# Two halves of a four-layer model as a pipeline: the L1 attention stage and the L3 tile layer merged slot by slot

**Profile.** One profiled execution on the slowest core, in us unless ns is written; L12 is line 12 of the kernel. 1 busy time (PEld: TensorE's weight loads), 2 busy tenths in 40 slices (PEclk: granted clock), 3 DMA queues, 4 the chain that ended last, 5 costly groups with the idle time before them and its releaser, 6 DMA issues.

```text
span 3891.5 us, 53406 instructions
## 1 busy us (share of the span) xinstructions
PE 2887.8 (74%) x21072; PEld 1979.8 (51%) x21128; DVE 1760.5 (45%) x4611; ACT 1191.9 (31%) x2074; POOL 486.4 (12%) x484
## 2 busy tenths in 40 slices
PE   4565667386587976868878789598786886879768
PEld 3453444384255644634645456256554553556446
DVE  3525453533754154265533533744235247542442
ACT  2125453021431324333223233431223224313242
POOL 0261110061310001021100000301000003100000
PEclk9687889598797898988868889697798997868989
DMA  3240001150010000101000001010000010100001
GB/s 106 97 114 6 11 5 35 47 167 11 0 45 2 1 1 1 40 1 44 2 1 1 1 1 40 1 44 2 1 1 1 1 40 0 45 1 1 1 1 39
DMA packets 48604, 92.88 MB, mean 24 GB/s; under 512 B 4161, under 2 KB 36929, under 8 KB 46273
## 3 DMA queue, kind: packets, MB, share of 16 engines
q1 hardware_dynamic: 37104, 80.74, 5.8%
q0 software_dynamic: 11264, 8.92, 1.5%
HBM read 78.90 MB, written 12.32 MB: 23 GB/s over the span
## 4 chain that ended last, share of the span: by engine, by line
PE 56%; DVE 19%; ACT 8%; DMA 6%; issue 5%; POOL 3%; SPq 1%; POOLq 1%; DVEq 1%; ACTq 0%; another core or an unknown queue 0%
PE bank L366 10%; PE bank L353 10%; PE bank L311 3%; DMA between<-x_out 3%; PE bank L355 2%; DVE arena L983 2%; DMA between<-arena,route_index 2%; POOL between L1846 2%; PE bank L2106 1%; PE bank L314 1%; PE bank L2836 1%; ACT arena L919 1%; ACT arena L1317 1%; PE bank L1228 1%; PE bank L2800 1%
## 5 line engine op out<-in xcount | busy, mean ns | idle before, releaser
L366 PEld LDWEIGHTS bank<-weights_page,arena 128*128 128x128 f32 x3200 | 418.8, 192 | 202.7 <-issue 167.8
L366 PE MATMUL bank<-weights_page,arena 128*128 128x128 f32 x3200 | 425.1, 277 | 10.0 <-DVE arena L410 5.4
L353 PE MATMUL bank<-nT,weights_page 128*128 128x512 f32 x800 | 425.9, 617 | 0.0
L311 PE MATMUL bank<-ident_bf 128*128 128x256 bf16 x1440 | 243.3, 347 | 201.7 <-SPq L115 181.4
L302 POOL TENSOR_TENSOR arena<-arena,weights_sb 128x4 f32<-128x4 f32 x64 | 64.7, 1010 | 2413.1 <-DVE arena L288 1853.9
L311 PEld LDWEIGHTS bank<-ident_bf 128*128 128x128 bf16 x1440 | 173.9, 124 | 264.6 <-issue 212.8
L532 DVE SCALAR_TENSOR_TENSOR x_res<-bank,arena,x_res 128x128 f32<-128x128 f32 x512 | 143.6, 343 | 349.5 <-PE bank L366 349.5
L390 ACT ACTIVATE arena<-bank,weights_sb 128x512 f32<-128x512 f32 x288 | 197.8, 687 | 287.6 <-PE bank L353 286.9
L892 PE MATMUL bank<-arena,weights_sb 128*128 128x512 f32 x128 | 111.4, 967 | 135.0 <-DVE arena L993 135.0
L320 ACT COPY nT<-bank 128x512 f32<-128x512 f32 x60 | 35.2, 586 | 552.8 <-PE bank L314 552.8
L410 DVE SCALAR_TENSOR_TENSOR arena<-bank,weights_page,arena 128x512 f32<-128x512 f32 x128 | 96.1, 750 | 170.3 <-ACT arena L395 154.5
(11 more groups left out here) (529 smaller groups left out, 5646.5 us busy)
## 6 DMA issues: line engine op xcount, KB each, us to landing
arena<-L_experts SPq DMA_DIRECT2D x32, 768.0 KB, 4.5
weights_page<-weights_L3f SPq DMA_DIRECT2D x16, 1024.0 KB, 7.8
weights_page<-weights_L1f SPq DMA_DIRECT2D x20, 788.0 KB, 6.6
x_next<-between SPq DMA_DIRECT2D x18, 256.0 KB, 2.9
weights_sb<-weights_resident SPq DMA_DIRECT2D x7, 609.5 KB, 7.9
between<-x_out SPq DMA_DIRECT2D x12, 256.0 KB, 2.4
n_and_scores<-arena SPq DMA_DIRECT2D x8, 288.0 KB, 2.4
weights_page<-weights_first SPq DMA_DIRECT2D x3, 727.5 KB, 9.8
```

What stands on the lines that cost most here:

```text
L311: nc.tensor.matmul(bank[:, 0:2 * P], k.identb[:, 0:P], k.identb[:, 0:2 * P], start=True, stop=True)
L353: ins = nc.tensor.matmul(k.bank[u % 2][:, :], self.first(u), self.src[:, :], start=True, stop=True)
L366: ins = nc.tensor.matmul(out, self.h[u % 2][:, t * P:(t + 1) * P], self.down(u), start=(i == 0 and t == 0), stop=last and not self.extra, ...
```

**Timings so far.**

| | before |
|---|---|
| median of 3 runs | 3907.36 us (3882.57 to 3911.58) |
| the profiled execution: its time, its span | 3893.32 us, 3891.5 us |
| granted TensorE clock, mean | 0.835 |
| TensorE matmul busy | 2887.8 us (74%) |
| VectorE busy | 1760.5 us (45%) |
| ScalarE busy | 1191.9 us (31%) |
| GpSimd busy | 486.4 us (12%) |
| chain that ended last | PE 56%, DVE 19%, ACT 8%, DMA 6% |

**Reference program.**

```python
# L1 attention: a selective scan over 16 states per channel
u = silu(causal_conv4(norm(x)));  dt = softplus(W_dt @ low_rank(n) + b_dt)
for n in range(16):                       # independent states
    a = exp(A[:, n] * dt)                 # decay
    h[t] = a[t] * h[t-1] + drive(a, u, dt)[t]
    y += C[n, t] * h[t] / ...
x = x + ((y + D * u) * silu(z)) @ W_out

# L3 ffn ("tile layer"): a small attention, then 8 experts, dense, of 4 tiles each
n = norm(x); x1 = n + attention(n; Wq, Wk, Wv, Wo);  x = x + 0.5 * x1
p = softmax(x1 @ Wg + bg)
x = x + 0.5 * sum_e p[e] * (relu(x1 @ W1[e] + b1[e]) @ W2[e] + b2[e])
```

**Patch.** The four groups become a pipeline of two halves: `first_half` (L1 and L2) of one group and `second_half` (L3) of the group before it. Group 0's first half and group 3's second half stand alone; the loop between them runs three times. In it, L1 attention of group g+1 and the first L3 ffn of group g form one stage, `Beside`. Both are now generators, and on each engine their parts are put down in turn: first a part of the L3 ffn ("back"), then one of L1 attention ("fore"). The L3 ffn works there in four of the eight PSUM banks and in an arena region, n, nT and semaphores of its own. The other stages stay whole. The page keeps the L3 weights; L1 ffn loads its weights in each of its stages, in four blocks of four units, with two buffers.

```diff
+class Beside:
+    def __init__(self, fore, back, lead):
+        self.fore, self.back, self.lead = fore, back, lead
+    def merge(self, fore, back):
+        n = 0
+        while True:
+            for _ in range(self.lead[n] if n < len(self.lead) else 1):
+                next(back, None)
+            n += 1
+            try:
+                next(fore)
+            except StopIteration:
+                break
+        for _ in back:
+            pass
...
 class L1Ffn:
...
+        self.block = [mem(self.BLOCK * self.UNIT) for _ in range(2)]
...
+    def arrives(self, pe, u):
+        if u % self.BLOCK == 0:
+            c = u // self.BLOCK
+            pe.wait_ge(self.k.sem(f"block_in{c % 2}"), 16 * (c // 2 + 1))
...
     def sync(self, sp):
-        pass
+        n = self.BLOCK * self.UNIT
+        for c in range(16 // self.BLOCK):
+            if c >= 2:
+                sp.wait_ge(self.k.sem("down_done"), self.BLOCK * (c - 1))
+            sp.dma_start(self.block[c % 2], self.weights[:, c * n:(c + 1) * n])\
+                .then_inc(self.k.sem(f"block_in{c % 2}"), 16)
...
 class L3Ffn:
...
         self.router.tensor(pe)
-        self.mlp.tensor(pe, {1: self.router.tensor_bias})
+        yield
+        pe.wait_ge(k.sem("logits_shifted"), 1)
+
+        yield from self.mlp.tensor_units(pe, {1: self.router.tensor_bias, 3: self.bias_taken})
...
 class L1Attn:
...
         pe.wait_ge(k.sem("C_parts"), 3)
-        for n in range(self.N + 1):
-            if n < self.N:
+        pe.wait_ge(k.sem("z_silu"), 1)
+        for step in range(self.STEPS):
+            n = step - 1
+            if 0 <= n < self.N:
                 if n >= 2:
                     pe.wait_ge(k.sem("hc"), n - 1)
-                nc.tensor.matmul(b[5 + n % 2][:, :], k.selb[:, n * P:(n + 1) * P], self.parts,
+                nc.tensor.matmul(b[n % 2][:, :], k.selb[:, n * P:(n + 1) * P], self.parts,
                                  start=True, stop=True).then_inc(k.sem("C_row"), 1)
-            if n >= 1:
-                pe.wait_ge(k.sem("hc"), n)
-                nc.tensor.matmul(b[4][:, :], k.w("ident"), self.hc[(n - 1) % 2], start=(n == 1), stop=(n == self.N),
+            yield
+            n = step - 3
+            if 0 <= n < self.N:
+                pe.wait_ge(k.sem("hc"), n + 1)
+                nc.tensor.matmul(b[2][:, :], k.w("ident"), self.hc[n % 2], start=(n == 0), stop=(n == self.N - 1),
                                  skip_group_check=True).then_inc(k.sem("y_sum"), 1)
+            yield
...
+    STEPS = N + 3
...
+        first_half = [l1_ffn, Alone(l1_attn), l1_ffn, l2_ffn, project, delta, mix, l2_ffn]
+        second_half = [Alone(l3_ffn)] + middle + [Alone(l3_ffn)]
+        both = [l1_ffn, Beside(l1_attn, l3_ffn, (1, 1, 2, 1, 2)), l1_ffn, l2_ffn] + middle + \
+            [project, delta, mix, l2_ffn, Alone(l3_ffn)]
```

More of the change, by code:

```diff
@@ L37 @@
 NB = GT // SEQ
-ARENA = 18176
+ARENA = 20800
+BESIDE_AT = 15488
 PAGE = 8192
@@ L122, in end, with __init__, own, sem @@
             if name in self.own:
-                self.own[name].n = 0
+                self.own[name].n = self.own_beside[name].n = 0
+class View:
+    def __init__(self, kit, x, beside):
+        self.kit, self.nc, self.ctx, self.x, self.beside = kit, kit.nc, kit.ctx, x, beside
+        self.identb, self.maskb, self.selb = kit.identb, kit.maskb, kit.selb
+        if beside:
+            self.n, self.nT, self.arena = kit.n_beside, kit.nT_beside, kit.arena[:, BESIDE_AT:]
+            self.bank = [kit.bank[i] for i in (4, 5, 6, 7, 6, 7, 6, 7)]
+        else:
+            self.n, self.nT, self.arena, self.bank = kit.n, kit.nT, kit.arena, kit.bank
+    @property
+    def own(self):
+        return self.kit.own_beside if self.beside else self.kit.own
+    def sem(self, name):
+        return self.kit.sem("beside_" + name if self.beside else name)
+    def w(self, name):
+        return self.kit.w(name)
+    def row(self, name, a, b, lo=0, hi=None):
+        return self.kit.row(name, a, b, lo, hi)
+class Beside:
[13 more added lines that the diff above has]
+            pass
+    def tensor(self, pe):
+        self.merge(self.fore.tensor(pe), self.back.tensor(pe))
+    def scalar(self, act):
+        self.merge(self.fore.scalar(act), self.back.scalar(act))
+    def vector(self, dve):
+        self.merge(self.fore.vector(dve), self.back.vector(dve))
+    def gpsimd(self, pool):
+        self.merge(self.fore.gpsimd(pool), self.back.gpsimd(pool))
+    def sync(self, sp):
+        pass
+class Alone:
+    def __init__(self, stage):
+        self.stage = stage
+    def tensor(self, pe):
+        for _ in self.stage.tensor(pe):
+            pass
+    def scalar(self, act):
+        for _ in self.stage.scalar(act):
+            pass
+    def vector(self, dve):
+        for _ in self.stage.vector(dve):
+            pass
+    def gpsimd(self, pool):
+        for _ in self.stage.gpsimd(pool):
+            pass
+    def sync(self, sp):
+        pass
 class Stream:
@@ L177, in swap, with hand_on, last @@
             self.load(eng, g + 2)
+    def hand_on(self, eng, name, g, store):
+        k = self.k
+        if name == "sp":
+            if store:
+                eng.wait_ge(k.out_done, 16)
+                eng.sem_clear(range(k.out_done.num, k.out_done.num + 1))
+                eng.sem_inc(k.sem("out_free"), 1)
+            eng.wait_ge(k.next_in, 16)
+            eng.sem_clear(range(k.next_in.num, k.next_in.num + 1))
+            eng.sem_inc(k.sem("next_here"), 1)
+        elif name == "dve":
+            own = k.own["dve"]
+            if store:
+                eng.wait_ge(k.sem("out_free"), 1)
+                own.step(k.nc.vector.tensor_copy(k.x_out[:, :, :], k.x_second[:, :, :]))
+            own.step(k.nc.vector.tensor_copy(k.x_second[:, :, :], k.x[:, :, :]))
+            eng.wait_ge(k.sem("next_here"), 1)
+            k.nc.vector.tensor_copy(k.x[:, :, :], k.x_next[:, :, :])
+        k.end(eng, name)
+        if name == "sp":
+            if store:
+                eng.dma_start(self.dst[:, bass.ds(g, 1)].rearrange("p o t d -> p (o t) d"), k.x_out[:, :, :])\
+                    .then_inc(k.out_done, 16)
+            self.load(eng, g + 3)
+    def last(self, eng, name, g):
+        k = self.k
+        if name == "sp":
+            eng.wait_ge(k.out_done, 16)
+            eng.sem_clear(range(k.out_done.num, k.out_done.num + 1))
+            eng.dma_start(self.dst[:, g:g + 1].rearrange("p o t d -> p (o t) d"), k.x_second[:, :, :])\
+                .then_inc(k.out_done, 16)
     def finish(self, eng, name):
@@ L336, in __init__ @@
         self.bias1, self.bias2, self.use, self.extra, self.tag = bias1, bias2, use, extra, tag
-        self.a = [mem(GT) for _ in range(2)]
+        self.arrives = arrives
+        self.a = [mem(GT) for _ in range(2 if kind != "plain" else 0)]
         self.h = [mem(GT) for _ in range(2)]
@@ L347, in tensor, with scalar, vector, tensor_units @@
     def tensor(self, pe, aside={}):
+        for _ in self.tensor_units(pe, aside):
+            pass
+    def scalar(self, act, aside={}):
+        for _ in self.scalar_units(act, aside):
+            pass
+    def vector(self, dve, aside={}):
+        for _ in self.vector_units(dve, aside):
+            pass
+    def tensor_units(self, pe, aside={}):
         k, nc = self.k, self.k.nc
         def up(u):
+            if self.arrives:
+                self.arrives(pe, u)
             if u >= 2:
@@ L537, with __init__, part @@
 class L1Ffn:
-    def __init__(self, kit):
-        self.k = kit
+    UNIT, BLOCK = 3 * P, 4
+    def __init__(self, kit, weights):
+        self.k, self.weights = kit, weights
         mem = Arena(kit)
+        self.block = [mem(self.BLOCK * self.UNIT) for _ in range(2)]
+        def part(u, i):
+            at = u % self.BLOCK * self.UNIT + i * P
+            return self.block[u // self.BLOCK % 2][:, at:at + P]
         self.norm = Norm(kit, mem, kit.x, 1e-5)
@@ L545, in __init__ @@
         self.mlp = Mlp(kit, mem, kit.nT, 16, 2, "gated", ACT.Silu,
-                       first=lambda u: kit.row("L1f_gate", u * P, (u + 1) * P),
-                       second=lambda u: kit.row("L1f_up", u * P, (u + 1) * P),
-                       down=lambda u: kit.row("L1f_down", u * D, (u + 1) * D),
+                       first=lambda u: part(u, 0), second=lambda u: part(u, 1), down=lambda u: part(u, 2),
                        bias1=lambda u: kit.row("L1f_gate_b", u, u + 1),
-                       bias2=lambda u: kit.row("L1f_up_b", u, u + 1), use=self.router.use)
+                       bias2=lambda u: kit.row("L1f_up_b", u, u + 1), use=self.router.use, arrives=self.arrives)
+    def arrives(self, pe, u):
+        if u % self.BLOCK == 0:
+            c = u // self.BLOCK
+            pe.wait_ge(self.k.sem(f"block_in{c % 2}"), 16 * (c // 2 + 1))
     def tensor(self, pe):
@@ L681, in __init__ @@
         self.pT = mem(NB, 2, SEQ)
-        self.router = Router(kit, mem, kit.nT, "L3f_", False, 0.5)
```

(160 more changed lines are left out.)

78 lines of the change are left out of this document (54 added, 24 removed).

**Estimate beforehand.** TensorE was taken to bound the merged unit part, and fixed-order chains the first part. Three stages of 50 + 80 + 12 = 142 us gain 96 us: 3907 - 96 + 12 = 3823 us, likely between 3760 and 3885.

**Effect.** New time over old: 0.9711, so faster.

| | before | after |
|---|---|---|
| median | 3895.79 us (4 runs) | 3782.7 us (4 runs, 3779.11 to 3790.12) |
| ratio after / before | | 0.9711, 95% interval 0.9662 to 0.9759 |
| the profiled execution: span | 3891.5 us | 3782.3 us |
| granted TensorE clock, mean | 0.835 | 0.841 |
| TensorE matmul busy | 2887.8 us | 2845.6 us |

The kernel became 113 us faster. Nearly the same work is done: TensorE's busy time falls by 1.5%, the others by under 1% (GpSimd's, 486.4 to 460.9 us, excepted). What went is time in which one engine worked and another stood.

The account below looks back on a forecast made before the run.

Parts of the forecast that it names:

- The overlap: Three merged stages: attention limited by VectorE beside a tile layer limited by TensorE, 142 us instead of 174.4, gain 32 us each.
- Which engine bounds the merged steps: Merged unit part: TensorE needs some 4.75 us a step, above VectorE's 3.3 plus its tile-layer share, with few waits.
- The unit part's length: Merged stage's unit part: sixteen steps are 76 us, with 4 for the router's bias, so 80 us.
- The part behind the last unit: End of each merged stage: two steps that only drain, and the output, take 12 us.
- The first part: Merged stage before unit 0, which needs the router behind softplus: about 50 us instead of 27.9 + 32.5.
- The way to a slower kernel: Merged stages: TensorE waits keep its clock near 0.68, steps 8 us, about 3980 us; slower by over 1%, chance 0.05.
- What is given back: Eight L1 expert layers load weights in blocks within the stage: 1 to 2 us each, 12 in all.

**Why the prediction was right, and where its sizes were off.**

The forecast was 3823 us within 3760 to 3885, faster by over 1% with a chance of 0.85; measured were 3782.7 us, a gain of 113 us against a kernel of 3895.8 where 84 had been forecast. The overlap came as forecast. The sizes missed on both sides: each merged stage gained 44 us and not 32, and some 20 us were given back and not 12. The two misses partly cancel, which is luck.

**The main cause.** Three times, an attention stage limited by VectorE and a tile layer limited by TensorE were laid over each other: 174 us of two stages became 130.4 us. With both left as separate stages in the same pipeline the kernel took 3919.1 us, 136 us more than merged and 0.5% more than before the change. With both in one stage but one behind the other on each engine it took 3917.9 us. So the rest of the change (the pipeline, the new loading of weights, the saved barrier), taken together, brought no gain.

**A part that was not said: TensorE's own time fell.** Its busy time over the two stages went from 128.0 to 109.7 us. The attention stage's matmuls ran at a granted clock of 0.70 and 0.68 when it stood alone, and in the scan's part between the tile layer's units at 0.98. The merged stage still has 20.7 us in which TensorE is idle; with 128.0 us of work it would have taken some 149 us, an estimate from these two numbers. No run separated what the clock gave from what the overlap gave.

**Which engine bounds the merged steps: right.** It was said that the unit part would be bound by TensorE at about 4.75 us a step (one state of the scan beside two units) with few waits. The terms named for it (two units of 1.75, a C row of 0.25, the matmul that sums the states, 0.9) add up to 4.65 only. The trace shows 4.57 us with no idle time before any matmul of the step, and TensorE busy in 72.7 of 73.7 us. With the state sum's matmul cut to 8 columns the step fell to 3.94 us, while TensorE's saving alone gives 3.84; the 0.1 left over lies in TensorE's next matmul.

**The unit part's length: too long by 6 us.** 80 us were put down as 16 steps of 4.75 and 4 for the router's bias. Measured were 73.7. A step is 0.18 us shorter, 2.9 us in all. The first four steps have no state sum yet, and the last four sums (0.87 us each, 3.5 in all) come behind the last unit. The part behind the last unit took 10.7 us where 12 were put down.

**The first part: mechanism right, size off by 4 us.** It was said that unit 0 would wait for the router behind softplus, and that 50 us were needed. It took 46.0, with 7.74 us of TensorE idle behind softplus. Two things make this wait. The tile layer has four banks instead of eight, so that unit 0 must wait until the router's logits are read; in the kernel before it started without that wait. And softplus stands ahead of the router on VectorE. The second is a matter of order and not of work, as turning the order round in every slot showed: the first part then took 41.4 us, the wait 0.80 us, and the kernel 3765.1 us. The same run disproved what I had expected of it, a first part up to 5 us longer: I had looked at softplus delaying the tile layer's residual, and not at the 6.04 us that VectorE idled for TensorE just ahead of it.

**The way to a slower kernel did not come.** The rival was that waits would hold the granted clock near the 0.68 of the scans, for about 3980 us. The trace has 0.98 in the unit part and 0.77 in the first part. The Trainium skill, in "TensorE: Matmul & The Clock Gate", section "Loop structure matters more than you think", says that the loop nest decides whether matmuls stay warm, which is to say at the high clock. The trace agrees: the same scan steps ran at 0.68 with TensorE busy for 33.0 of 53.5 us, and at 0.98 with two units put between them.

**What is given back: the failed step.** It was said that the L1 expert layers would pay 12 us for loading their weights inside the stage; that was an allowance without a measured row behind it. The eight stages took 433.6 us before and 430.4 after: nothing. Yet the rest of the change costs about 0.5% (1.003 to 1.0069 for the kernel with both stages separate), some 20 us. Between the two profiled executions 22 us were given back. Of these 11.3 lie in the five tile layers that still stand alone, 475.3 us before and 486.7 after; in the profiles of all five kernels with the pipeline they take 11 to 17 us more than before. TensorE's busy time in the five grew by 8.5 us, 416.5 to 425.0, with the same matmuls, at granted clocks of 0.87 to 0.91 against 0.89 to 0.92. So most of it is a lower clock there, and why the clock is lower was not shown. Four banks cost less: unit 0's wait for the logits is 0.80 us where nothing else stands ahead of the router, and in the kernel with both stages separate one such layer took 90.7 us in four banks at a clock of 0.94. Of the rest, 5.6 us lie ahead of the loop, 4.0 in L2 attention, 3.0 in the L2 ffn with the first hand-on of the group's state, and 1.6 in L3 attention, less the 3.2 of the L1 ffn. The 4.0 are within what L2 attention differs by from one kernel to the next (600 to 621 us in the five, 609 before). The other causes stay open.

**What to carry to other kernels.**

Look for two independent stages with different limiting engines, and add up the work of each engine over both: the larger sum is the floor of the merged stage, and mixing the lists in small slots, each using values one step old, came within 2% of it in the steady part. Take TensorE's work at the clock that it will have when merged. The busy times of the separate profile add up to 128.0 us here, and merged it was 109.7. Putting both into one stage without mixing gave nothing. In the parts with long chains the order within a slot matters: put the long independent work of an engine (here softplus) where that engine would wait for the other chain anyway, and not between that chain's last value and its consumer. Dividing the PSUM banks between two lists can add waits that neither had, as unit 0's for the router here.

**What the runs showed of the hardware that was not expected.**

The scan got faster by being merged. Its instruction of the same shape in the kernel before and in the changed one, minimum, median and maximum in ns:

```profile
L983 DVE TENSOR_TENSOR_SCAN arena<-arena x64: 1221/1768/1776, 993.2 to 3267.8; 128x514 f32<-128x514 f32 x64
```

```profile
L1213 DVE TENSOR_TENSOR_SCAN arena<-arena x64: 1214/1222/2237, 998.8 to 2878.8; 128x514 f32<-128x514 f32 x64
```

The median fell from 1.77 to 1.22 us, while single ones took 2.24. The second row also holds the 16 scans of the one attention stage that stands alone, and there they still take 1.77. In the scans alone each step starts GpSimd's add 0.5 us ahead of the scan, and the scan takes 1.77; in the merged steps the scan mostly starts first and takes 1.22, and then GpSimd's add takes 1.42 instead of 1.18:

```profile
2133.67 1.22 DVE L1213 TENSOR_TENSOR_SCAN arena<-arena 128x514 f32<-128x514 f32 x1
...
2134.45 1.43 POOL L1251 TENSOR_TENSOR arena<-arena 128x512 f32<-128x512 f32 x1 [2.90 <-ACT arena L1153]
```

The last scan of each stage in the kernel before has no add beside it, and took 1.22 us too.

The Trainium skill, in "SBUF — State Buffer", section "Who interferes with whom", says that a VectorE instruction with two SBUF inputs and a GpSimd instruction that reads SBUF exclude each other, and that the order of issue decides who waits. The trace agrees: of two that overlap, the one that started second was lengthened. With 0.68 us of the add left when the scan started, the scan took 0.55 us longer. In the merged stage it cost nothing, since TensorE set the step.
